# Centring the layer-norm weights by a TensorE product with (identity minus 1/256)

**Profile.** How to read it: one execution, slowest core, us unless ns; L and a number is a source line. 1 busy time by engine, 2 the same in 40 slices (tenths; PEclk the granted TensorE clock), 3 DMA queues, 4 the chain that set the end, 5 groups by cost and what they waited for, 6 DMA issues and landing times. The chain is left out here.

```text
span 485.2 us, 8324 instructions
## 1 busy us (share of the span) xinstructions
PE 466.5 (96%) x2968; PEld 419.7 (87%) x2968; DVE 345.5 (71%) x910; ACT 283.1 (58%) x519; POOL 239.2 (49%) x197
## 2 busy tenths in 40 slices
PE   7699899999999999999999999999999999999993
PEld 7478789898999998999998989899989899999993
DVE  4667748777877768786777877787777868565557
ACT  3338656756665674756665675666656475656530
POOL 1237635464646456465546546564545643444430
PEclk9979989999999999999999999999999999999997
DMA  8410303050411314040221405031210001010111
GB/s 311 111 45 19 69 0 88 2 130 2 113 18 60 72 45 88 2 121 10 95 38 44 88 0 131 3 108 23 70 18 35 11 2 45 0 45 0 45 45 43
DMA packets 60713, 26.62 MB, mean 55 GB/s; under 512 B 55552, under 2 KB 56192, under 8 KB 60416
## 3 DMA queue, kind: packets, MB, share of 16 engines
q1 hardware_dynamic: 60672, 26.09, 20.0%
HBM read 17.69 MB, written 8.39 MB: 54 GB/s over the span
## 5 line engine op out<-in xcount | busy, mean ns | idle before, releaser
L363 POOL TENSOR_TENSOR hid_l<-hid,hid_h 128x512 fp32r<-128x512 f32 x128 | 168.5, 1318 | 202.0 <-ACT hid_h L418 201.9
L405 ACT ACTIVATE relu<-hid_ps 128x512 f32<-128x512 f32 x128 | 76.5, 598 | 123.6 <-PE hid_ps L851 122.7
L851 PE MATMUL y_ps<-wdn_h,hid_l 128*128 128x256 f32 x480 | 136.3, 284 | 0.0
L850 PE MATMUL y_ps<-wdn_l,hid_h 128*128 128x256 f32 x480 | 136.2, 284 | 0.0
L849 PE MATMUL y_ps<-wdn_h,hid_h 128*128 128x256 f32 x480 | 135.7, 283 | 0.0
L849 PE MATMUL hid_ps<-x2T_h,wup_h 128*128 128x512 f32 x256 | 105.5, 412 | 0.8 <-DVE x2T_l L662 0.8
L850 PE MATMUL hid_ps<-x2T_l,wup_h 128*128 128x512 f32 x256 | 100.4, 392 | 0.0
L851 PE MATMUL hid_ps<-x2T_h,wup_l 128*128 128x512 f32 x256 | 100.3, 392 | 0.0
L730 DVE SCALAR_TENSOR_TENSOR cnt<-y_ps,bound,cnt 128x256 f32<-128x256 f32 x240 | 98.4, 473 | 0.2
L850 PEld LDWEIGHTS y_ps<-wdn_l,hid_h 128*128 128x128 f32 x480 | 91.9, 191 | 4.9
L849 PEld LDWEIGHTS y_ps<-wdn_h,hid_h 128*128 128x128 f32 x480 | 91.8, 191 | 5.0
(11 more groups left out here) (132 smaller groups left out, 582.8 us busy)
## 6 DMA issues: line engine op xcount, KB each, us to landing
xs<-x_dram SPq DMA_DIRECT2D x15, 512.0 KB, 3.5
out_dram<-x SPq DMA_DIRECT2D x15, 512.0 KB, 2.6
x_block<-x_dram SPq DMA_DIRECT2D x104, 64.0 KB, 2.8
hid<-w_up_dram SPq DMA_DIRECT2D x1, 1024.0 KB, 6.9
x<-w_down_dram SPq DMA_DIRECT2D x1, 1024.0 KB, 9.0
xs<-x_dram SPq DMA_DIRECT2D x2, 256.0 KB, 2.8
out_dram<-x SPq DMA_DIRECT2D x1, 256.0 KB, 2.0
out_dram<-x SPq DMA_DIRECT2D x2, 128.0 KB, 1.9
```

Source lines behind the costliest of these rows:

```text
L363: nc.gpsimd.tensor_tensor(hid_l[:, i % 2, c, :], hid[:, c % 4, :], hid_h[:, i % 2, c, :].bitcast(f32), ALU.subtract).then_inc(hid_ready, 1)
L405: nc.scalar.activation(relu[:, c % 2, :], hid_ps[c % 2][:, :], ACT.Relu).then_inc(relu_done, 1)
L850: mm(dst, a[0], b[1], start=False, stop=False)
L851: return mm(dst, a[1], b[0], start=False, stop=stop)
```

**Old kernel.**

- median of 3 executions: 486.31 us (486.06 to 487.08)
- the profiled execution, own time: 487.05 us
- its span in the profile: 485.2 us
- mean granted TensorE clock over the span: 0.984
- PE busy: 466.5 us, 96%
- PEld (weight loads) busy: 419.7 us, 87%
- DVE busy: 345.5 us, 71%
- ACT busy: 283.1 us, 58%
- POOL busy: 239.2 us, 49%

**Computes.**

```python
n = layernorm(x)                                  # over the 256 values of a token, no gain, no bias
Q, K, V = n @ wq.T, n @ wk.T, n @ wv.T            # 64 wide
x = x + (Q @ (K.T @ V) * sqrt(3 / 64)) @ wo.T     # linear attention, per batch of 1024 tokens
n = layernorm(x)
y = square(relu(n @ W_fc.T)) @ W_proj.T           # 256 -> 1024 -> 256
x = x + spikes(y) / 5                             # number of spikes of a 5-step membrane: counts of y above 5 thresholds
```

**Patch.** All centring is done by TensorE: for each block k of the input values, PSUM gets (identity - 1/256) times weight block k plus (-1/256) times the other block. ScalarE then takes the high half and VectorE the low half straight from PSUM. w_up comes in four blocks of 128x512 instead of two averages, each in a bank that is free at that point. GpSimd no longer makes w_up's low halves. The lists of the lead-in are put in another order: k and v ahead of q, and two of the dummy-transposing places are gone. In the first step, the k/v projection of group 3 and what belongs to it (its moments, its deviation, its scaling) come sooner, and ScalarE makes the second high half of w_down there. In later steps, VectorE turns the next x after the low half of q and the energy instead of before.

```diff
--- before.py
+++ after.py
@@ -90,7 +90,8 @@
         wup_h, wup_l = (sb(f"wup_{s}", [P, EC, HID], f32r) for s in "hl")
         wdn_h, wdn_l = (sb(f"wdn_{s}", [P, FC, EMB], f32r) for s in "hl")
         ident = sb("ident", [P, P])
-        averager = sb("averager", [P, P])
+        centre = sb("centre", [P, P])
+        minus_mean = sb("minus_mean", [P, P])
 
         xs = sb("xs", [P, RING, GE])
         x1 = sb("x1", [P, RING, GE])
@@ -131,6 +132,18 @@
         e_ps = bank("e_ps")
 
 
+        def small_centred(which):
+
+            return (y_ps[0], e_ps)[which][:, 0:2 * EC * HEAD].rearrange("p (k n) -> p k n", k=EC)
+
+        def up_block(b):
+
+            return (hid_ps[0], hid_ps[1], kv_ps, e_ps)[b][:, :]
+
+        def up_columns(b):
+
+            return b % EC, slice(b // EC * HID // 2, (b // EC + 1) * HID // 2)
+
         def by_matmul(r, n):
 
             return isinstance(r, int) and n < 3
@@ -173,11 +186,11 @@
         x1_free = [sem(f"x1_free{n}") for n in range(RING)]
         w_loaded = {n: sem(f"w_loaded_{n}") for n in ("kv", "qq", "o", "up", "down")}
         ident_zero, ident_ready, half_ready = sem("ident_zero"), sem("ident_ready"), sem("half_ready")
-        averager_ready, mean_done = sem("averager_ready"), sem("mean_done")
+        minus_mean_ready, centre_ready = sem("minus_mean_ready"), sem("centre_ready")
         wkv_centred, wq_centred = sem("wkv_centred"), sem("wq_centred")
         wkv_high, wkv_ready = sem("wkv_high"), sem("wkv_ready")
         wq_high, wq_ready = sem("wq_high"), sem("wq_ready")
-        wup_mean, wup_centred = sem("wup_mean"), sem("wup_centred")
+        wup_centred = sem("wup_centred")
         wup_high, wup_ready = sem("wup_high"), sem("wup_ready")
         wdn_high, wdn_ready = sem("wdn_high"), sem("wdn_ready")
         stats_done = [sem(f"stats{n}_done") for n in (1, 2)]
@@ -311,13 +324,16 @@
         @block.gpsimd
         def _(pool):
             nc.gpsimd.memset(ident[:, :], 0.0).then_inc(ident_zero, 1)
-            nc.gpsimd.memset(averager[:, :], 1.0 / EMB).then_inc(averager_ready, 1)
+            nc.gpsimd.memset(minus_mean[:, :], -1.0 / EMB).then_inc(minus_mean_ready, 1)
             nc.gpsimd.memset(neg_half[:, :], -0.5).then_inc(half_ready, 1)
             for level in range(NUM_STEPS):
                 nc.gpsimd.memset(theta[:, level:level + 1], THETA[level]).then_inc(theta_ready, 1)
             pool.wait_ge(ident_zero, 1)
             nc.gpsimd.affine_select(out=ident[:, :], in_=ident[:, :], compare_op=ALU.not_equal, fill=1.0, base=0,
                                     pattern=[[-1, P]], channel_multiplier=1).then_inc(ident_ready, 1)
+            pool.wait_ge(ident_ready, 1)
+            pool.wait_ge(minus_mean_ready, 1)
+            nc.gpsimd.tensor_tensor(centre[:, :], ident[:, :], minus_mean[:, :], ALU.add).then_inc(centre_ready, 1)
             pool.wait_ge(half_ready, 1)
 
             def inverse_deviation(r, n):
@@ -325,13 +341,6 @@
                 pool.wait_ge(moments_ready, upto(r, n + 1))
                 nc.gpsimd.tensor_tensor(rstd1[:, n % RING, :], ve[n % 2][:, :], neg_half[:, :], ALU.pow)\
                     .then_inc(rstd_ready, 1)
-
-            def low_half_of_up(h):
-
-                pool.wait_ge(wup_high, h + 1)
-                cols = slice(h * HID // 2, (h + 1) * HID // 2)
-                nc.gpsimd.tensor_tensor(wup_l[:, :, cols], wup_raw.rearrange("p (k n) -> p k n", k=EC)[:, :, cols],
-                                        wup_h[:, :, cols].bitcast(f32), ALU.subtract).then_inc(wup_ready, 1)
 
             def kv_low_half(r, n):
 
@@ -365,30 +374,32 @@
 
             def step(r, i):
                 for c in range(FC):
-                    if c == (1 if is_first(r, i) else 4) and there(r, i + 3):
-                        inverse_deviation(r, 2 if is_first(r, i) else i + 3)
+                    if c == 4 and there(r, i + 3) and not is_first(r, i):
+                        inverse_deviation(r, i + 3)
+                    if is_first(r, i) and c in (1, 6):
+                        inverse_deviation(r, 2 if c == 1 else 3)
                     if c == 7 and there(r, i + 3) and not is_first(r, i):
                         kv_low_half(r, i + 3)
                     if c == 2 and there(r, i + 3) and not is_first(r, i):
                         x_low_half(r, i + 3)
                     if there(r, i):
                         low_half(r, i, c)
-                if is_first(r, i):
-                    inverse_deviation(r, 3)
 
             inverse_deviation(0, 0)
             inverse_deviation(0, 1)
-            low_half_of_up(0)
-            low_half_of_up(1)
             low_half_of_weights(wdn_high, wdn_raw, wdn_h, wdn_l, wdn_ready, 0)
             low_half_of_weights(wdn_high, wdn_raw, wdn_h, wdn_l, wdn_ready, 1)
             steps(pool, step)
 
         @block.scalar
         def _(act):
-            def high_half_of_weights(centred, raw, high, out_high):
-                act.wait_ge(centred, 1)
-                nc.scalar.activation(high[:, :, :], raw, ACT.Copy).then_inc(out_high, 1)
+            def high_half_of_kv():
+                act.wait_ge(wkv_centred, 1)
+                nc.scalar.activation(wkv_h[:, :, :], small_centred(0), ACT.Copy).then_inc(wkv_high, 1)
+
+            def high_half_of_q():
+                act.wait_ge(wq_centred, 1)
+                nc.scalar.activation(wq_hl[:, :, 0, :], small_centred(1)[:, :, 0:HEAD], ACT.Copy).then_inc(wq_high, 1)
 
             def half_of_columns(loaded, raw, high, out_high, h):
 
@@ -406,9 +417,6 @@
 
             def square(r, i, c):
                 act.wait_ge(relu_done, upto(r, i, FC, c + 1))
-                if i == 0 and c == 1:
-                    act.wait_ge(wup_ready, 2)
-
                 if there(r, i - 1) or c > 3:
                     act.wait_ge(hid_ready, upto(r, i, FC, c - 3))
                 nc.scalar.activation(hid[:, c % 4, :], relu[:, c % 2, :], ACT.Square).then_inc(hid_done, 1)
@@ -474,12 +482,11 @@
                 for k in range(EC):
                     nc.scalar.activation(x2T_h[:, n % 2, k, :], x1_turned(n, k), ACT.Copy).then_inc(x2T_high, 1)
 
-            def high_half_of_up(h):
-
-                act.wait_ge(wup_centred, 2 * h + 2)
-                cols = slice(h * HID // 2, (h + 1) * HID // 2)
-                nc.scalar.activation(wup_h[:, :, cols], wup_raw.rearrange("p (k n) -> p k n", k=EC)[:, :, cols], ACT.Copy)\
-                    .then_inc(wup_high, 1)
+            def high_half_of_up(b):
+
+                act.wait_ge(wup_centred, b + 1)
+                k, cols = up_columns(b)
+                nc.scalar.activation(wup_h[:, k, cols], up_block(b), ACT.Copy).then_inc(wup_high, 1)
 
             def first_step():
 
@@ -491,6 +498,8 @@
                     if c == 0:
                         xT_high_half(0, 2)
                         xT_high_half(0, 3)
+                    if c == 1:
+                        half_of_columns(w_loaded["down"], wdn_raw, wdn_h, wdn_high, 1)
                     if c == 2:
                         kvT_out(0, 2)
                     if c == 3:
@@ -499,7 +508,6 @@
                         kv_high_half(0, 2)
                     if c == 5:
                         x2T_high_half(0, 1)
-                    if c == 6:
                         kvT_out(0, 3)
                 high_half(0, 0, FC - 1)
                 kv_high_half(0, 3)
@@ -533,23 +541,23 @@
                     high_half(r, i, FC - 1)
 
 
-            high_half_of_weights(wkv_centred, wkv_raw[:, :], wkv_h, wkv_high)
-            act.wait_ge(wq_centred, 1)
-            nc.scalar.activation(wq_hl[:, :, 0, :], wqq_raw.rearrange("p (k s n) -> p k s n", k=EC, s=2)[:, :, 0, :], ACT.Copy).then_inc(wq_high, 1)
+            high_half_of_kv()
+            high_half_of_q()
             xT_high_half(0, 0)
             xT_high_half(0, 1)
             kvT_out(0, 0)
             kv_high_half(0, 0)
-            q_high_half(0, 0)
             kvT_out(0, 1)
             high_half_of_up(0)
             kv_high_half(0, 1)
+            q_high_half(0, 0)
+            energy_first_half(0, PER_BATCH - 1)
             q_high_half(0, 1)
-            energy_first_half(0, PER_BATCH - 1)
-            half_of_columns(w_loaded["down"], wdn_raw, wdn_h, wdn_high, 0)
             eo_high_half(0, PER_BATCH - 1)
             high_half_of_up(1)
-            half_of_columns(w_loaded["down"], wdn_raw, wdn_h, wdn_high, 1)
+            half_of_columns(w_loaded["down"], wdn_raw, wdn_h, wdn_high, 0)
+            high_half_of_up(2)
+            high_half_of_up(3)
             x2T_high_half(0, 0)
             steps(act, step)
 
@@ -561,18 +569,20 @@
             nc.vector.memset(credit[:, 0:1], 0.0).then_inc(y_free, 2)
             for n, s in enumerate(x1_free):
                 nc.vector.memset(credit[:, 1 + n:2 + n], 0.0).then_inc(s, 16)
-            def low_half_of_weights(out_high, raw, high, low, ready):
-                dve.wait_ge(out_high, 1)
```

(121 more changed lines are left out.)

**Effect.** Change in run time: -1.6%.

The kernel after takes 479.13 us (median of 4 executions, 478.47 to 479.14), beside 486.63 us before (4 executions). The ratio is 0.9843 with a 95% interval of 0.9826 to 0.9860: 1.6% faster, 7.5 us.

The account below looks back on a forecast made before the run. TensorE was taken as busy nearly always once steps run, with losses in lead-in and seam: 486.3 - 6 - 3.9 + 1.0 + 0.5 = 477.9 us. Predicted 478.0 us, 8 times in 10 between 475.0 and 482.0.

Parts of the forecast that it names:

- TensorE's wait of 4.81 us: Lead-in: TensorE's wait for the low half of k and v of group 1 was expected to be nearly gone.
- the low clock behind this wait: Lead-in: clock at 0.55 for 6 us after the wait, costing 2.7 us, should go too.
- some 5 us of additional fp32 products: Centring on TensorE: about 3.8 us more for w_up and 1.5 us for small weights, 1.5 us put on the path.
- The sum for the lead-in: Lead-in: gains of 7.5 us together, less 1.5 us of added products on the path, about 6 us.
- ScalarE's 1.04 us more in the first step: First step: ScalarE, nearly as loaded as TensorE, has 1.04 us more work; counted as a cost of 1.0 us.
- these 3.9 us should mostly go: Seam after first step: wait of 2.42 us for group 3's k and v, plus some 1.5 us of low clock.
- The 0.5 us allowed for new small waits: First step: an allowance of 0.5 us, added as a cost, for new small waits.

Follow-up runs that it names:

- the first four runs: Kernel before with lead-in order only, GpSimd's first w_up subtraction moved, or wait filled; kernel after with old first-step lists: 483.84, 485.54, 485.10, 479.72 us.
- the last two runs: Kernel before with w_up still averaged but its work placed behind k, v, q and energy, 478.99 us; kernel before with only the new first-step order, 486.22 us.

**Why the prediction was right, and which of its terms were wrong.**

The forecast was 478.0 us (475.0 to 482.0), and 479.13 us was measured, with the ratio at 0.9843. The main cause: in the kernel before, work on w_up stood ahead of k, v and the energy of group 1 in the lists of the lead-in, and q ahead of k and v, and the first step waited for it. With w_up still averaged and still centred by VectorE, with TensorE's averages where the change has its first centring products and with ScalarE's high halves of w_up behind k, v, q and the energy, the kernel took 478.99 us and the first step started at 29.42 us. The changed kernel starts it at 29.62 us, the one before at 36.32 us. Centring by identity minus 1/256 with halves taken from PSUM, the part that gives the change its name, adds nothing that can be measured: with the old lists of the first step in both, the kernel with the new centring took 479.72 us (ratio 0.9871, 0.9845 to 0.9897) and the one with the averages 478.99 us (0.9851, 0.9828 to 0.9873).

Point by point:

- That TensorE's wait of 4.81 us for the low half of k and v of group 1 would go: right. The energy products start at 18.64 instead of 23.73 us. The forecast gave two reasons, GpSimd's subtraction and k and v ahead of q. A third stood unnamed in ScalarE's list: w_up's high half, which waited 3.41 us for VectorE's centring and held the high half of k and v of group 1 back by some 1.6 us. Another 1.8 us is about the length of the two q projections (0.92 us each), which stood in TensorE's list ahead of the turning of k and v of group 1. About 1.7 us of those 5.1 us was GpSimd's subtraction beside VectorE's: with the first GpSimd subtraction alone moved to VectorE, VectorE's took 0.69 instead of 2.42 us, and the kernel gained 1.2 us. With k and v alone put ahead of q it gained 2.9 us and met a new wait of 2.36 us, since the high half of w_up still stood ahead of q's. The full gain came with w_up's high half out of the way of both.
- That the low clock behind this wait cost 2.7 us: right in kind, a little large. With the wait filled by 40 dummy transposes the stretch ran at 1.00 instead of 0.55 in the profiled execution, and the way from the energy products to the first step was 2.15 us shorter; the kernel gained 1.6 us.
- That of some 5 us of additional fp32 products 1.5 us would lie on the path: rather too much, as far as two executions tell. From the energy products to the first step the changed kernel takes 10.98 us; with averages in place of the first centring products it is 29.42 - 18.87 = 10.55 us. That is 0.4 us as a net difference. The kernel with the averages also waits 0.94 us for VectorE ahead of its attention products, which the changed one does not, so the additional products themselves may take up to some 1.4 us. The sum for the lead-in was 6 us, and 6.70 us came.
- That ScalarE's 1.04 us more in the first step would cost all of it: not measured by itself. From the first step's start to the attention products of group 2, at full clock and with the old lists of the first step, it took 32.61 us with this work in the step (one kernel) and 32.11 and 32.14 us without it (two kernels), 0.5 us more. With the new lists it is the other way round, 32.33 us with it and 32.91 us without it, so no fixed cost can be given. "Nearly as loaded as TensorE" was also too strong: from 36.0 to 58.3 us of the kernel before, ScalarE was busy for 17.89 us and TensorE for 21.83 us.
- The step that failed: "these 3.9 us should mostly go", the wait and the low clock at the seam between the first step and the next. I counted the wait of 2.42 us and the clock behind it as gained. But what ends that wait is a chain (projection, deviation, scaling, halves) whose start was not freed. Moved ahead of the energy of group 2, the projection of group 3 waits 1.57 us for the low half of k and v of group 2. (The two groups share a PSUM bank, but VectorE's scaling had read it for the last time at 42.69 + 0.69 = 43.38 us, and the semaphore that the projection waits for comes at the low half's end, 45.04 us. Waiting for the scaling instead was not tried.) GpSimd's deviation of group 3 starts only at 50.68 us, behind a low half of hid that itself waits for the delayed up projection; and 0.65 us of wait is left at the seam, and 0.27 us for the energy. That is 2.5 us of waits, where the old lists had 2.42 us at the seam and 0.15 us before it. The 0.5 us allowed for new small waits was too little. With the old lists of the first step put back into the changed kernel it took 479.72 us, which cannot be told from 479.13 us; with the new lists alone in the kernel before it took 486.22 us against 486.82 us. The step is worth about 0.6 us by those medians (1.4 and 0.5 us by the ratios), not 3.9, and only the second difference is clear of its interval, just.
- What the profile shows beyond that at the seam is the clock. From the first step's start to the attention products of group 2 the changed kernel is 1.31 us shorter (32.33 against 33.64 us), and the kernel before loses about 3 x 0.49 = 1.5 us of that stretch to a clock of 0.51. Where the clock stayed at 1.00, the old first step took 32.11 and 32.14 us. The changed first step as a whole is thus no shorter than the old one at full clock, and in these executions the gain behind the lead-in is the clock's. Three other kernels with a wait of 2.4 to 2.6 us there (the old first step in each) kept 1.00 in their profiled execution. Two with the old lead-in's low stretches partly kept (only the order changed; only GpSimd's subtraction moved) had the low clock there too, with a mean of 0.52 and 0.72 from 60 to 66 us. So this part is not a fixed gain. Over executions, the changed kernel had a mean clock of 0.995 to 0.997 each time, while the same kernel with the old lists of the first step ranged from 0.993 (481.39 us) to 0.996 (478.83 us). Four executions each are too few to price that.

That the total came out near the forecast is in part luck, as errors of opposite sign met. The lead-in gave 0.7 us more than the 6 us of the forecast. From the first step on, the forecast had a net gain of 3.9 - 1.0 - 0.5 = 2.4 us, and 1.31 us came.

The Trainium skill, in "SBUF — State Buffer", section "SBUF: two separate sides", says that an instruction of VectorE with two SBUF inputs and one of GpSimd that reads SBUF exclude each other for a whole instruction. The traces agree: before, GpSimd's subtraction ended at 20.79 + 2.34 = 23.13 us, and VectorE's, started at 21.26 us, ended 0.55 us after that, which is most of its 0.69 us alone.

**What to carry to other kernels.**

Before changing how a preparation is computed, ask where it stands in each engine's list: work that is needed late but waits on a slow partner, placed ahead of work that is needed now, blocks the whole list, and moving it can be worth all of the gain, as here. When a wait is to be removed by starting its last link sooner, follow the chain back to the link that is not free yet; else the wait only moves, here from 2.42 us at the seam to 1.57 us before it and 0.65 us at it. Price a wait of TensorE with the clock behind it: filling one with dummies gave 1.6 us without moving any work.

**What the runs showed of the hardware that was not expected.**

- The same wait does not always bring the low clock. At the seam, the kernel before has a wait of 2.42 us and then 0.51 for 3 us, the one with only the order of the lead-in changed had 2.40 us and then a mean of 0.52 for 6 us (60 to 66 us), and the one with only GpSimd's subtraction moved 2.43 us and a mean of 0.72 over the same 6 us. Three other kernels had 2.38 us (the wait of the lead-in filled with dummies), 2.42 us (w_up averaged, its work put later) and 2.58 us (the changed kernel with the old lists of the first step) at the same place, and 1.00 all through. After waits of 4.81 and 3.09 us the clock was low in the profiled executions, and after 1.57 us it stayed at 1.00.
- The low clock of these traces is the half, 1.2 of 2.4 GHz, and values between come from stretches that hold both. Read by the microsecond, the kernel with only the order of the lead-in changed has 0.95 from 58 to 59 us, then 0.50 six times, 0.64 and 1.00; its 0.72 from 24 to 30 us is 0.89, 0.50, 0.50, 0.50, 0.91 and 1.00. The Trainium skill, in "TensorE: Matmul & The Clock Gate", section "What's actually happening", says that the granted ratio has only two values, a half and full. These traces agree.
- That makes a spread of executions that looks like noise and is in good part the clock. The kernel before took 485.7 to 486.4 us in those with a mean clock of 0.989 or 0.990 on the chip of the first four runs, and 486.8 to 487.7 us in those with 0.984. On the chip of the last two runs the two groups touch: 485.9 to 486.8 us, and 486.7 to 488.3 us.
- An instruction of VectorE as small as 128x4 is held too: the addition that gives ve took 0.67 us in the first step of the changed kernel, while GpSimd's low halves of hid were running, and 0.17 us in the lead-in, where GpSimd was idle.
